# A four-layer metaformer on one core: the first routing of each expert layer placed inside the convolution ahead of it, row writes ahead, more buffers

## The chip, the cores and the metric

One core of a Trainium2 chip runs the whole program in one launch. The metric is the device time of an execution in microseconds (us), from its first to its last instruction with what lies around them; smaller is better.

## The reference, cut to what matters

`x` is 16 images of 64 channels and 16 x 16 places, 4096 tokens of 64 numbers in all. Four layers follow each other. Each adds a "convolution" of the normalised `x` to `x`, then an expert layer of the normalised tokens:

```
x = x + conv(layernorm_over_channels(x))
t = tokens(x);  t = t + experts(layernorm(t));  x = images(t)
```

The four convolutions are: 0, a projection whose result is replaced by the nearest of 1024 codes; 1, a windowed attention of 8 heads; 2, a sum over places weighted by the square of their cosine; 3, the like with a batch norm over all images. An expert layer is:

```
probs = softmax(t @ gate_w + gate_b); top2 = two largest
out = sum over experts e of weight[token, e] * (gelu(t @ W1[e] + b1[e]) @ W2[e] + b2[e])
```

Layers 0 and 3 have 8 experts of 128 inner columns, layer 1 has 8 of 64 (and adds the normalised tokens too), layer 2 has 16 gated experts of 128 (`silu(t @ w1) * (t @ w2)`). Layers 1 and 2 divide the two weights by their sum. Only two experts of a token have a weight, but all experts are computed for all tokens.

## The kernel before, in words

`X` holds all tokens in SBUF, 32 tiles of 128 tokens by 64. The engines TensorE (PE), ScalarE (ACT), VectorE (DVE), GpSimd (POOL) and the queue engine SyncE (SP) each run one program written out by hand, and wait for each other on semaphores. A convolution or an expert layer is one stage; `barrier` (L100) ends a stage on the four compute engines: each drains and waits for the other three. SyncE takes no part in barriers.

**Convolutions.** Convolution 0 (`c0_*`) takes eight groups of four tiles: TensorE's scores (`c0_scores`, L316), VectorE's `argmax` (L453), GpSimd's gather of codes by indirect DMA and its `add` (L508). Convolution 1 (`c1_*`) is a software pipeline over 16 images: `c1_slots` (L1106) goes through slots j = -4 to 18, and in each slot an engine does its steps, each for image j plus the step's lead. Convolutions 2 and 3 are loops over eight pairs of images, `turn` (L1423, L1590) and `second` (L1644, L1726); in them VectorE takes a pair's statistics (`ln_stats`, L119), GpSimd their inverse root (`ln_rstd`, L129), and VectorE or ScalarE goes on from there. All of a convolution's steps, and the weights' preparation (`prepare_pe`, `prepare_act`), stand ahead of the barrier; all of an expert layer's stand behind it.

**Expert layers** (`ffn_*`, L597 to L1096) work in four blocks ("supers") of 8 tiles, 1024 tokens, laid out as two halves of 512. Block by block comes the routing:

- `stats` on VectorE (L865), then `scale`, `centre`, `norm` on GpSimd (L1001 to L1020),
- `tokens`: four transposes on TensorE (L629) and a copy `xT` on ScalarE (L786),
- `logits`: eight matmuls (L638); `router` on VectorE (L870): bias, largest values, their indices, two comparisons; `exps` on ScalarE (L795),
- `combine` on VectorE (L895): the weights `cw`; `weights`: four transposes (L662) and a copy `cwT` (L799),
- SyncE writes `cwT` to DRAM as rows (L619), waits until that has landed, and reads each row back as a broadcast over partitions into a slot of `cwb` (`share`, L602).

The work itself goes in units, one per group of 128 inner columns: 8 units a block in layers 0 and 3 (G = 8), 4 in layer 1, 16 in layer 2. In layers 0 and 3 ("POST"), a unit is an up matmul (`first`, four matmuls of 512 columns at L688), two gelus (L824), a down matmul (`down`, four at L693), VectorE's weighing of the output (`weigh_outputs`, L946) and GpSimd's sum (`sum_outputs`, L1042). In layer 1 ("PRE"), VectorE and GpSimd each weigh one half of the gelu's result (L943, L1038) ahead of the down matmul, and a unit needs four broadcasts. In layer 2, GpSimd scales the inputs of the second up matmul by the weights (`scale_inputs`, L1022), so that matmul waits for a broadcast; VectorE multiplies silu and second up (`gate`, L927).

The steps of the later blocks are put between units: the table `LEADS` (L571) says how many units ahead of its block each step stands, and `due` (L579) lists the steps at unit i on each engine. At a layer's start block 0's routing stands alone, and block 1's follows at once where its lead reaches ahead of unit 0. TensorE's order for a unit in layers 0 and 3 is

```
for i in range(2, U):
    first(i + 2)
    extras(i, 2)
    down_apart(i)
```

There are 4 slots (2 pairs in layer 1), three inner buffers (`m.hid`), and the row write of a block stands in SyncE's queue behind all broadcasts of the block before. A broadcast into a slot waits until the slot's last user is done. At the end of a layer come `back` (four transposes, L647) and `add` (L918) of the last two blocks.

## Time and profile before

| what | us |
|---|---|
| median of three runs (least, greatest) | 1149.59 (1140.08, 1156.65) |
| the profiled execution | 1153.84 |
| its span, first to last instruction | 1152.1 |
| mean granted TensorE clock, share of full speed | 0.816 |
| TensorE matmuls busy | 905.9 (79%) |
| VectorE, ScalarE, GpSimd busy | 584.0, 440.5, 378.9 |
| on the chain that ended last | TensorE 59%, VectorE 18%, "issue" 10% |

A row of the timeline gives the start, the duration, the engine, the line, the operation with tile written and tiles read, the shape, and how many instructions are merged; the bracket at the end says how long the engine stood idle before and what it waited for.
### The profile page before, as it was taken

The numbers are of one execution on the slowest core, as the hardware profiler recorded it, in microseconds if no ns is written. First come the engines' busy times: TensorE is split into PE (matmuls) and PEld (weight loads), VectorE is DVE, ScalarE is ACT, GpSimd is POOL, SyncE is SP. The second block draws the span as 40 slices with busy tenths as digits, with TensorE's granted clock in tenths as the row PEclk, the third lists the DMA queues.
The fourth block names the chain that finished last, engine by engine and source line by source line (L and its number), as shares of the span: only waits on it lengthen the run. The fifth ranks groups of instructions, "written<-read, shape, count | busy, mean of one in ns | idle before, by whom it ended". The sixth has DMA issues, their size and how long they took to land.

```text
span 1152.1 us, 17924 instructions
## 1 busy us (share of the span) xinstructions
PE 905.9 (79%) x5919; PEld 437.7 (38%) x5919; DVE 584.0 (51%) x1956; ACT 440.5 (38%) x774; POOL 378.9 (33%) x455
## 2 busy tenths in 40 slices
PE   4676746896899999845868995699999977756896
PEld 1222222222567676632216773233333324541221
DVE  6978744542445554344536654456464455334543
ACT  2221125553344444323532322244344324645563
POOL 0334343545223232135231002445334421022543
PEclk9978768997589999966796555799999975766997
DMA  9300002330000000002330000322222200002332
GB/s 176 60 16 8 9 5 78 96 102 23 1 2 3 3 2 2 3 1 81 106 112 0 0 0 0 99 78 85 85 83 85 83 1 1 0 0 66 87 109 74
DMA packets 48776, 52.48 MB, mean 46 GB/s; under 512 B 18918, under 2 KB 27258, under 8 KB 48698
## 3 DMA queue, kind: packets, MB, share of 16 engines
q1 hardware_dynamic: 47674, 50.43, 15.9%
q0 software_dynamic: 1024, 1.05, 0.5%
q8 instruction: 44, 0.72, 0.3%
q14 instruction: 34, 0.28, 0.1%
HBM read 49.75 MB, written 1.70 MB: 45 GB/s over the span
## 4 chain that ended last, share of the span: by engine, by line
PE 59%; DVE 18%; issue 10%; ACT 5%; POOL 4%; DMA 1%; SPq 1%; DVEq 1%; POOLq 1%; ACTq 0%
PE ps L688 17%; PE ps L693 11%; PE ps L1163 4%; DVE best L457 2%; PE ps L328 2%; DVE code L461 2%; PE ps L1446 2%; PE ps L1208 2%; PE ps L1135 2%; PE ps L1158 2%; DVE stats L122 1%; PE ps L1576 1%; PE ps L642 1%; PE ps L1567 1%; PE ps L1419 1%
## 5 line engine op out<-in xcount | busy, mean ns | idle before, releaser
L693 PE MATMUL ps<-work,down 128*64 128x512 f32 x576 | 165.7, 656 | 25.6 <-DVE work L961 11.4
L688 PE MATMUL ps<-xT,wall 64*128 64x512 f32 x576 | 175.2, 692 | 0.8 <-ACT work L824 0.8
L935 DVE TENSOR_TENSOR work<-aq,ps 128x512 f32<-128x512 f32 x128 | 82.2, 683 | 105.9 <-PE ps L688 105.8
L824 ACT ACTIVATE work<-ps,b1t 128x512 f32<-128x512 f32 x160 | 101.0, 683 | 91.2 <-PE ps L688 90.9
L1031 POOL TENSOR_TENSOR work<-xT,cwb 128x512 f32<-128x512 f32 x64 | 81.7, 1276 | 119.1 <-PE ps L688 106.8
L819 ACT ACTIVATE aq<-ps 128x512 f32<-128x512 f32 x128 | 69.5, 594 | 128.9 <-PE ps L688 128.9
L1050 POOL TENSOR_TENSOR work<-work 128x512 f32<-128x512 f32 x56 | 71.2, 1272 | 79.2 <-DVE work L961 78.2
L688 PEld LDWEIGHTS ps<-xT,wall 64*128 64x128 f32 x576 | 54.9, 207 | 103.5 <-issue 100.8
L961 DVE SCALAR_TENSOR_TENSOR work<-ps,b1t,cwb 128x512 f32<-128x512 f32 x64 | 47.4, 749 | 77.9 <-PE ps L693 69.2
L688 PE MATMUL ps<-work,wall 64*128 64x512 f32 x256 | 74.2, 656 | 15.9 <-POOL work L1031 9.0
L693 PEld LDWEIGHTS ps<-work,down 128*64 128x64 f32 x576 | 30.2, 141 | 118.1 <-issue 48.5
L1003 POOL TENSOR_SCALAR veps<-mv 128x8 f32<-128x8 f32 x16 | 3.5, 219 | 164.7 <-DVE mv L125 164.5
L1312 DVE TENSOR_REDUCE maxr<-ps 128x4 f32<-128x640 f32 x32 | 26.4, 825 | 58.7 <-PE ps L1163 58.7
L1272 ACT ACTIVATE pt<-ps 128x864 f32<-128x864 f32 x32 | 28.5, 891 | 71.5 <-PE ps L1163 71.5
L505 POOL DMA_INDIRECT zq<-in_L_conv_emb_dram,code x32 | 31.4, 981 | 67.4 <-DVE code L461 62.1
L131 POOL TENSOR_SCALAR veps<-mv 128x4 f32<-128x4 f32 x24 | 6.9, 286 | 130.0 <-DVE mv L125 129.6
L1158 PE MATMUL ps<-sight 32*128 32x160 bf16 (+2 forms) x512 | 35.8, 243 | 15.6 <-issue 11.5
L122 DVE BATCH_NORM_STATS2 stats<-X 128x6 f32<-128x64 f32 (+1 forms) x224 | 32.2, 212 | 30.1 <-POOL xn L1016 21.8
L457 DVE MAX8 best<-ps 128x8 f32<-128x1024 f32 x32 | 39.3, 1227 | 14.7 <-PE ps L328 12.5
L688 PEld LDWEIGHTS ps<-work,wall 64*128 64x128 f32 x256 | 19.9, 188 | 68.5 <-POOL work L1031 50.0
L635 PE MATMUL ps<-ident,xn 128*128 128x128 f32 x64 | 13.6, 349 | 34.8 <-POOL xn L1016 34.8
L328 PE MATMUL ps<-mt,xa 128*128 128x512 bf16 x128 | 39.4, 438 | 0.0
(230 smaller groups left out, 1667.0 us busy)
## 6 DMA issues: line engine op xcount, KB each, us to landing
cwb<-weight_rows SPq DMA_DIRECT2D x320, 128.0 KB, 3.0
wall<-in_L_ffn_w_dram SPq DMA_DIRECT2D x4, 512.0 KB, 10.5
wall<-in_L_ffn_W_dram SPq DMA_DIRECT2D x4, 256.0 KB, 9.5
out_dram<-tokens SPq DMA_DIRECT2D x8, 128.0 KB, 1.7
tokens<-in_x_dram SPq DMA_DIRECT2D x1, 896.0 KB, 5.3
emb<-in_L_conv_emb_dram SPq DMA_DIRECT2D x2, 256.0 KB
down<-in_L_ffn_W_dram SPq DMA_DIRECT2D x2, 256.0 KB
down<-in_L_ffn_w_dram SPq DMA_DIRECT2D x1, 512.0 KB
```

The source lines that it names most:

```text
L328: ins = pe.matmul(m.ps[:, 2 * (j % 2) + k, :], z, codes[:, k * 512:(k + 1) * 512], start=(n == 0), stop=(n == len(passes) - 1))
L457: n = o.step(dve.max(m.best[:, j, :], sc))
L688: ins = pe.matmul(m.ps[:, bank + half, :], m.wall[r, at + g * P:at + (g + 1) * P], x[r, :], start=True, stop=True)
L693: ins = pe.matmul(m.ps[half * C:half * C + C, bank, :], m.down[l][:, n % G, :], m.hid[:, n % 3, half, :], start=start, stop=True, skip_gro ...
L819: act.activation(m.silu[:, n % 2, half, :], m.ps[:, 4 * (n % 2) + half, :], ACT.Silu).then_inc(s.f_silu, 1)
L824: act.activation(m.hid[:, n % 3, half, :], m.ps[:, 2 * (n % 2) + half, :], ACT.Gelu, bias=bias)\
L935: dve.tensor_tensor(m.hid[:, n % 3, half, :], m.silu[:, n % 2, half, :], m.ps[:, 2 + half, :], ALU.mult)\
L961: dve.scalar_tensor_tensor(y, m.ps[:, 4 + n % 2, :], b2, slot, ALU.add, ALU.mult).then_inc(s.f_hw, 1)
L1031: pool.tensor_tensor(m.xs[:, n % 2, :], m.xT[:, n // G % 2, :], slot, ALU.mult).then_inc(s.f_pw, 1)
L1050: pool.tensor_tensor(acc, acc, m.part[:, k % 2, :], ALU.add).then_inc(s.f_pw, 1)
L1158: pe.matmul(m.ps[:, h, at_of(g, h):at_of(g, h) + w], m.place[r, g, t * P:(t + 1) * P], m.unseen[r, g, lo:lo + w], start=True, stop=True)
L1163: ins = pe.matmul(m.ps[:, h, at_of(g, h):at_of(g, h) + w], fixed[r, i % RING, g, t * P:(t + 1) * P], moving[r, i % RING, g, lo:lo + w], st ...
```

## The change

The routing steps are taken out of `ffn_pe`, `ffn_act`, `ffn_dve` and `ffn_pool` into functions of their own, which the convolutions call too. They get buffers of their own (`fstats`, `fmv`, `fveps`, `frstd`, `fxc`, `fxn`), so that they don't meet the convolution's.

- Block 0's routing stands inside the convolution ahead of its layer: in convolution 0 around the last two groups, in convolution 1 in slots 12 to 17 (`also`), in convolutions 2 and 3 around the last two or three turns, which are peeled out of their loops. For layer 0 block 1's statistics, for layer 1 block 1's statistics and norm stand there too.
- The first statistics (and norm or inverse) of convolutions 1, 2 and 3 stand at the end of the layer ahead.
- Block 1's routing has unit numbers of its own (`SECOND`); the later blocks' leads are changed.
- Layers 0 and 3 take units by twos on TensorE: two ups, the steps due, two downs. There are four inner buffers instead of three.
- Six slots instead of four (three pairs in layer 1). The row write of the next block stands `ROWS_AHEAD` units ahead of the block's end in SyncE's queue; the wait for its landing stays at the block's start.
- `prepare_pe` and `prepare_act` stand inside convolution 0; some of its tiles (`emb`, `z_rest`, `xa`, `xb`) lie in tiles of convolution 1, which makes the room.

```diff
 # c0_pe
     turn(PAIRS - 3, 1)
+    prepare_pe(pe, nc, m, s)
     turn(PAIRS - 2, 0, 1)
-    turn(PAIRS - 1, 1, 0)
+    tokens, logits, weights = ffn_pe_routing(pe, m, s, 0)
+    c0_scores(pe, m, s, PAIRS - 1, 0, 1)
+    c0_scores(pe, m, s, PAIRS - 1, 1, 1)
+    pe.wait_ge(s.prepared, 1)
+    tokens(0)
+    c0_scores(pe, m, s, PAIRS - 1, 2, 1)
+    c0_scores(pe, m, s, PAIRS - 1, 3, 1)
+    pe.wait_ge(s.ld_up, 16 * UP_LOADS)
+    logits(0)
+    weights(0)
 # c0_act, at the end
+    tokens(0)
+    exps(0)
+    weights(0)
 # c0_dve
     turn(PAIRS - 3, 1)
+    stats, router, combine = ffn_dve_routing(dve, m, s, 0)
+    dve.wait_ge(s.c0_added, 2)
+    stats(0)
     turn(PAIRS - 2, 0, last=True)
     for j in range(PT):
         argmax(PAIRS - 1, j)
+    router(0)
+    combine(0)
+    dve.wait_ge(s.c0_added, 4)
+    stats(1)
 # c0_pool
     turn(PAIRS - 2, last=True)
+    scale, centre, norm = ffn_pool_norm(pool, m, s, 0)
+    scale(0)
+    centre(0)
+    norm(0)
     add(PAIRS - 2)
...
-SLOTS = 4
+SLOTS = 6
+HIDS = 4
...
 LEADS = {
-    4: dict(stats=12, scale=10, centre=9, norm=8, tokens=7, logits=6, router=6, exps=5, combine=4, weights=4, back=2, add=1),
-    8: dict(stats=17, scale=15, centre=14, norm=13, tokens=10, logits=9, router=8, exps=6, combine=5, weights=5, back=4, add=3),
-    16: dict(stats=32, scale=30, centre=28, norm=26, tokens=16, logits=15, router=14, exps=12, combine=11, back=13, add=12,
-             weights=6),
+    4: dict(stats=8, scale=7, centre=7, norm=6, tokens=5, logits=5, router=5, exps=4, combine=4, weights=3, back=2, add=1),
+    8: dict(stats=13, scale=12, centre=11, norm=10, tokens=9, logits=8, router=8, exps=7, combine=6, weights=5, back=4, add=3),
+    16: dict(stats=28, scale=27, centre=26, norm=25, tokens=18, logits=17, router=16, exps=14, combine=13, back=12, add=11,
+             weights=8),
 }
+SECOND = {
+    4: dict(tokens=0, logits=1, router=1, exps=2, combine=2, weights=3),
+    8: dict(tokens=3, logits=4, router=4, exps=5, combine=5, weights=6),
+    16: dict(tokens=3, logits=4, router=4, exps=5, combine=6, weights=8),
+}
+ROWS_AHEAD = {4: 1, 8: 1, 16: 2}
...
 # ffn_sync
-    for sb in range(SUPERS):
+    def write(sb):
         sp.wait_ge(s.f_cwt, S0 + sb + 1)
         sp.dma_start(m.rows[l, sb, 0:2 * E, :], m.cwT[0:2 * E, sb % 2, :]).then_inc(s.f_cwo, 16)
-        sp.wait_ge(s.f_cwo, 16 * (S0 + sb + 1))
-        for g in range(G):
-            share(sb * G + g)
+    write(0)
+    for n in range(U):
+        sb, g = divmod(n, G)
+        if g == G - ROWS_AHEAD[G] and sb + 1 < SUPERS:
+            write(sb + 1)
+        if g == 0:
+            sp.wait_ge(s.f_cwo, 16 * (S0 + sb + 1))
+        share(n)
 # ffn_pe
-    tokens(0)
-    logits(0)
     first(0)
     first(1)
+    if f["gated"]:
+        second(0)
     if POST[l]:
-        for i in range(2):
+        for i in range(0, U, 2):
             first(i + 2)
+            first(i + 3)
+            extras(i)
+            extras(i + 1)
             down_apart(i)
-        weights(0)
-        for i in range(2, U):
-            first(i + 2)
-            extras(i, 2)
-            down_apart(i)
+            down_apart(i + 1)
 # ffn_dve
-    stats(0)
-    stats(1)
-    router(0)
-    combine(0)
+    if l > 1:
+        stats(1)
...
+    if l + 1 < len(FFN):
+        dve.wait_ge(s.f_added, S0 + 1)
+        if l == 0:
+            c1_stats(dve, m, s, 0)
+            c1_stats(dve, m, s, 1)
+        elif l == 1:
+            c2_stats(dve, m, s, 0)
+        else:
+            c3_stats(dve, m, s, 0)
     add(SUPERS - 2)
     add(SUPERS - 1)
 # ffn_pool, ahead of the units (block 0 and 1 of all layers stood here)
     if f["gated"]:
         scale_inputs(0)
         scale_inputs(1)
+    if l != 1:
+        scale(1)
+        centre(1)
+        norm(1)
 # ffn_pool, behind the units
+    if l == 0:
+        c1_norm(pool, m, s, 0)
+        c1_norm(pool, m, s, 1)
+    elif l == 1:
+        c2_inverse(pool, m, s, 0)
+    elif l == 2:
+        c3_inverse(pool, m, s, 0)
 # c1_slots calls also(j) at the end of slot j: TensorE
+        if j == IMAGES - 2:
+            pe.wait_ge(s.c1_mc, IMAGES)
+            turn_tokens(0)
+        elif j == IMAGES - 1:
+            router_logits(0)
+        elif j == IMAGES + 1:
+            turn_weights(0)
 # VectorE
+        if j == IMAGES - 4:
+            dve.wait_ge(s.c1_added, 4)
+            router_stats(0)
+        elif j == IMAGES - 2:
+            dve.wait_ge(s.c1_added, 8)
+            router_stats(1)
+        elif j == IMAGES - 1:
+            router(0)
+        elif j == IMAGES:
+            combine(0)
 # c2_pe (c3_pe alike)
-    with pe.Fori(0, PAIRS - 1) as p:
+    with pe.Fori(0, PAIRS - 2) as p:
         turn(p, True)
+    turn_tokens, router_logits, turn_weights = ffn_pe_routing(pe, m, s, 2)
+    turn_tokens(0)
+    turn(PAIRS - 2, True)
+    router_logits(0)
     turn(PAIRS - 1, False)
+    turn_weights(0)
 # c2_dve (c3_dve alike)
-    stats(0)
     norm(0, True)
-    with o.turns(PAIRS - 1, 6) as p:
+    with o.turns(PAIRS - 3, 6) as p:
         turn(p, True)
+    router_stats, router, combine = ffn_dve_routing(dve, m, s, 2)
+    dve.wait_ge(s.c2_added, 3)
+    router_stats(0)
+    turn(PAIRS - 3, True)
+    turn(PAIRS - 2, True)
+    router(0)
+    combine(0)
     turn(PAIRS - 1, False)
 # c2_pool
+    with o.turns(PAIRS - 3, 1) as p:
+        inverse(p + 1)
+    scale, centre, norm = ffn_pool_norm(pool, m, s, 2)
+    scale(0)
+    centre(0)
+    norm(0)
+    inverse(PAIRS - 2)
+    inverse(PAIRS - 1)
```

ScalarE's and GpSimd's parts in convolution 1 stand in the same slots: ScalarE copies `xT` in slot 14, takes `exps` in slot 16 and `cwT` in slot 17; GpSimd norms block 0 in slot 12 and block 1 in slot 15. In convolution 3 GpSimd's norm stands at its program's end.

## Rows read from the trace of the kernel before

**Rows 1.** Windows by stage: layer 0, then convolution and layer in turn; columns as above.
```profile
156.10:270.80 114.70, 87.54 (x336) 27.81 (x336) 52.82 (x244) 57.16 (x85) 51.16 (x44) 0.85 0.25 75
270.80:498.40 227.60, 200.19 (x3168) 145.10 (x3168) 100.46 (x320) 92.96 (x193) 63.56 (x128) 0.89 0.01 2
498.40:600.40 102.00, 66.66 (x216) 22.55 (x216) 42.94 (x244) 39.31 (x57) 41.65 (x36) 0.70 0.26 84
600.40:702.05 101.65, 90.40 (x304) 67.96 (x304) 55.52 (x176) 24.96 (x48) 9.64 (x16) 0.55 0.00 0
702.05:936.50 234.45, 205.58 (x848) 68.40 (x848) 116.66 (x352) 88.46 (x153) 97.23 (x80) 0.93 0.24 73
936.50:1025.35 88.85, 60.31 (x354) 41.20 (x354) 41.01 (x144) 45.86 (x88) 10.38 (x18) 0.64 0.00 0
1025.35:1138.60 113.25, 86.84 (x336) 27.80 (x336) 52.81 (x244) 57.03 (x85) 51.19 (x44) 0.85 0.28 76
```

**Rows 2.** Timeline of layer 0: VectorE's start; TensorE's fourth down, a unit, a wait.
```profile
157.14 1.11 DVE L122 BATCH_NORM_STATS2 stats<-X 128x6 f32<-128x64 f32 x8 [4.83 <-POOLq L102]
...
193.31 1.98 PE L693 MATMUL ps<-work,down 128*64 128x512 f32 x4
...
201.14 0.66 PE L635 MATMUL ps<-ident,xn 128*128 128x128 f32 x4
...
203.79 1.06 PE L642 MATMUL ps<-wg,xT 128*128 128x16 f32 x8
204.79 1.08 PE L693 MATMUL ps<-work,down 128*64 128x512 f32 x4
205.79 1.13 PE L688 MATMUL ps<-xT,wall 64*128 64x512 f32 x4
...
239.84 0.60 PE L667 MATMUL ps<-ident,cw 128*16 128x128 f32 x4 [2.23 <-DVE cw L916]
```

**Rows 3.** Windows: layer 0's first routing step by step, and layer 2's first broadcast.
```profile
159.20:163.45 4.25, 0.00 (x0) 0.00 (x0) 0.00 (x1) 0.00 (x0) 3.96 (x4) 0.50 0.00 0
163.50:167.30 3.80, 3.00 (x14) 2.59 (x14) 1.70 (x16) 1.88 (x2) 1.78 (x2) 0.50 0.02 4
167.30:170.35 3.05, 3.05 (x8) 1.09 (x8) 2.88 (x30) 1.01 (x2) 2.14 (x3) 0.50 0.00 0
172.30:173.95 1.65, 1.65 (x8) 0.39 (x8) 0.00 (x0) 1.60 (x4) 0.00 (x0) 0.84 0.00 0
173.95:175.35 1.40, 1.40 (x8) 0.32 (x8) 1.18 (x6) 1.39 (x2) 0.00 (x0) 1.00 0.00 0
719.50:728.10 8.60, 1.04 (x4) 0.43 (x4) 0.00 (x0) 2.96 (x4) 1.27 (x2) 0.50 0.34 96
```

**Rows 4.** Timeline of layer 1: SyncE's broadcasts of first and last block, first down.
```profile
520.87 21.46 SPq L608 DMA_DIRECT2D cwb<-weight_rows  x16
...
538.80 1.98 PE L693 MATMUL ps<-work,down 128*64 128x512 f32 x4 [5.70 <-POOL work L1038]
...
582.43 10.06 SPq L608 DMA_DIRECT2D cwb<-weight_rows  x16
```

**Rows 5.** Timeline of layer 2, TensorE: its first down.
```profile
736.27 1.08 PE L693 MATMUL ps<-work,down 128*64 128x512 f32 x4
```

**Rows 6.** Timeline of layer 3, TensorE: its fourth down.
```profile
1061.95 1.98 PE L693 MATMUL ps<-work,down 128*64 128x512 f32 x4
```

**Rows 7.** Waits: TensorE in convolution 2; VectorE in convolution 3's second phase.
```profile
PE ps L1419 <- DVE pt L1508: 3.4, 7, 1.6
...
DVE pt L1731 <- ACT pt L1658: 12.9, 7, 1.9
```

**Rows 8.** Timeline of layer 1: a cast beside GpSimd, and one alone.
```profile
511.10 1.26 POOL L1020 TENSOR_TENSOR X<-X,xn 128x512 f32<-128x512 f32 x1
511.19 1.20 DVE L888 CAST topf<-topi 128x16 f32<-128x16 uint32 x1
...
527.26 0.17 DVE L888 CAST topf<-topi 128x16 f32<-128x16 uint32 x1
```

More of the change, by code:

```diff
@@ L660, in back, with extras @@
         ins.then_inc(s.f_bps, 1)
-    def weights(sb):
-        pe.wait_ge(s.f_cwd, S0 + sb + 1)
-        if f["gated"] and sb > 1:
-            pe.wait_ge(s.f_added, S0 + sb - 1)
-        for t in range(TQ):
-            ins = pe.transpose(m.ps[0:2 * E, 7, t * P:(t + 1) * P], m.cw[:, t * 2 * E:(t + 1) * 2 * E], m.ident[:])
-        ins.then_inc(s.f_cps, 1)
-    def extras(i, first_i):
-        for T, step in due(G, i, first_i, "tokens", "logits", "back", "weights"):
+    def extras(i):
+        for T, step in due(G, i, "tokens", "logits", "back", "weights"):
             if step == "tokens":
@@ L692, in down @@
         for half in range(2):
-            ins = pe.matmul(m.ps[half * C:half * C + C, bank, :], m.down[l][:, n % G, :], m.hid[:, n % 3, half, :],
+            ins = pe.matmul(m.ps[half * C:half * C + C, bank, :], m.down[l][:, n % G, :], m.hid[:, n % HIDS, half, :],
                             start=start, stop=True, skip_group_check=True)
@@ L916, in combine, with ffn_dve @@
         dve.tensor_tensor(cw, a, b, ALU.add).then_inc(s.f_cwd, 1)
+    return stats, router, combine
+def ffn_dve(dve, nc, m, s, l):
+    f = FFN[l]
+    G, U, S0 = GROUPS[l], UNITS[l], SUPERS * l
+    u0, g0, d0, p0 = UNITS_BEFORE[l], GELU_BEFORE[l], DVE_BEFORE[l], POOL_BEFORE[l]
+    stats, router, combine = ffn_dve_routing(dve, m, s, l)
     def add(sb):
@@ L963, in extras @@
     def extras(i):
-        for T, step in due(G, i, 0, "router", "add", "combine", "stats"):
+        for T, step in due(G, i, "router", "add", "combine", "stats"):
             if step == "router":
@@ L1103, in at_of, with c1_slots @@
     return 0 if g == 0 else NEAR
-def c1_slots(steps):
+def c1_slots(steps, also):
     for j in range(-4, IMAGES + 3):
@@ L1111, in c1_slots @@
                 step(j + lead)
+        also(j)
 def c1_pe(pe, nc, m, s):
@@ L1608, in c3_pe @@
     tokens(PAIRS)
-    with pe.Fori(0, PAIRS - 1) as r:
+    with pe.Fori(0, PAIRS - 2) as r:
         turn(r, True)
+    turn_tokens, router_logits, turn_weights = ffn_pe_routing(pe, m, s, 3)
+    turn_tokens(0)
+    turn(PAIRS - 2, True)
+    router_logits(0)
     turn(PAIRS - 1, False)
+    turn_weights(0)
 def c3_act(act, nc, m, s):
@@ L1740, in c3_dve, with c3_inverse @@
     inverse_norms(0)
-    with dve.Fori(0, PAIRS - 1) as r:
+    with dve.Fori(0, PAIRS - 3) as r:
         second(r, True)
+    router_stats, router, combine = ffn_dve_routing(dve, m, s, 3)
+    dve.wait_ge(s.c3_added, 3)
+    router_stats(0)
+    second(PAIRS - 3, True)
+    second(PAIRS - 2, True)
+    router(0)
+    combine(0)
     second(PAIRS - 1, False)
+def c3_inverse(pool, m, s, p):
+    wait_apart(pool, m, s.c3_mv, p + 1)
+    ln_rstd(pool, m.pool_order, m, PT, 1e-6, s.c3_rstd)
 def c3_pool(pool, nc, m, s):
     o = m.pool_order
-    with o.turns(PAIRS, 1) as p:
-        wait_apart(pool, m, s.c3_mv, p + 1)
-        ln_rstd(pool, o, m, PT, 1e-6, s.c3_rstd)
+    with o.turns(PAIRS - 1, 1) as p:
+        c3_inverse(pool, m, s, p + 1)
     pool.wait_ge(s.c3_bmv, 1)
```

309 lines of the change are left out of this document (191 added, 118 removed), and 2 rows, old and new, of the table SEMS.

## The prediction

> **What bounds the kernel now.** I read the page's slices first, then the busy time by stage, then the chain of waits at each seam between a convolution and the expert layer behind it, then TensorE's waits inside the layers.
>
> The stages [rows 1] show two kinds of stretch. In the steady part of an expert layer TensorE is the bound: in layer 0 a unit is one down and one up that start 1.00 and some 1.06 us apart, back to back [rows 2]. At each layer's start it idles or runs at half clock: layer 1 has 66.7 us of TensorE work in 102.0 us at a mean granted clock of 0.70 [rows 1]. The reason is one serial chain per layer, shown by its pieces for layer 0 [rows 3]: statistics 1.7 (1.9 with their gap), GpSimd norm 4.25, turning and logits 3.8, router 3.05, table load and exp 1.65, combine 1.4. Behind it come cwT, the row write, the broadcast and, in layer 2, the scaling: 8.6 us from the weight transposes to the scaled input (last row of [rows 3]), with 1.04 us of TensorE work.
>
> How long a layer takes to get going: layer 0's convolution ends at 156.1 and the fourth down (unit 3) starts at 193.31, 37.2 us [rows 1, 2]; layer 1's first down comes 40.4 us after 498.4 [rows 1, 4]; layer 2's 34.2 us after 702.05 [rows 1, 5]; layer 3's fourth at 1061.95, 36.6 us after 1025.35 [rows 1, 6].
>
> **The change part by part.** A profiled execution takes 1153.84 us (span 1152.1); the median of the runs is 1149.59, 4.25 lower. I sum against the first and take the same off the second.
>
> *First routing into the convolutions: what the convolutions pay.* Convolution 0 follows VectorE. It gets 1.9 us of statistics before its seventh group; the turning of the inputs waits some 0.7 us for GpSimd's norm, which stands between two groups of gathers there; behind the last argmax come router 3.05, combine 1.4 and the second statistics 1.9, 6.3 us, of which 3.8 lies beside the last gathers (VectorE now idles 4.83 us up to 157.14, so it is done at 152.3 and GpSimd at 156.1, [rows 2]). With drains: end at 161.4, **+5.3**.
> Convolution 1 is bound by TensorE (200 of 227.6 us, [rows 1]), VectorE has room until the last three slots. There the logits (about 0.7), the router before the last images' sums (2.3 of its 3.05) and the combine before the last additions (1.4 and some 0.6 for what layer 1 has more) are on the path: **+5.0**. Bounds 0 (the waits there hide all) and 11 (both statistics and norms too).
> Convolution 2: TensorE waits for VectorE's diagonal in seven turns, 3.4 us with the longest 1.6 [rows 7], a fraction in each of the others, so that chain has no slack. Statistics (1.9) and GpSimd's norm (4.25, ahead of the next inverse in GpSimd's queue) delay it by 6.1 less the 1.2 that overlaps the next statistics, 4.9; turning 1.0 and logits 1.9 at half clock; router and combine before the last turn another 0.95: **+8.75**. Bounds 3 (TensorE's work alone) and 14.
> Convolution 3, second phase: VectorE waits 1.9 us a turn for ScalarE [rows 7], which takes the statistics; turning and its copy hold the next turn 2.4, exp and router hold the last 3.8, **+6.4** with 0.2 left of the statistics. Bounds 2 and 10.
> The statistics and inverse of the next convolution's first pair at the end of layers 1 and 2 take **2.6** off convolutions 2 and 3 each; the like for convolution 1 moves as much into GpSimd's tail as it takes away: 0.
>
> *What layers 0 and 3 gain.* After the barrier four ups run (two at 2.0, as slow as the down at 193.31, two at about 1.5), the last held by the gelus, until 7.1; then at the fast rows two downs 2.0, two ups 2.1, the turning 0.6, one down 1.0: the fourth down starts 12.7 us after the barrier. The row at 193.31 has three things behind it that this has not: logits 1.0, weights 0.6, and a wait of about 1.2 for the combine. So 15.5 us against 37.2 and 36.6; layer 3's barrier waits 1.45 us for cwT. **-21.7** and **-19.7**. The broadcast is no limit: written about 1 us before the barrier in layer 0, it lands some 5 us behind it, ahead of the first down at 7.1.
>
> *Units by twos, four inner buffers, new leads.* TensorE's work per unit stays. Each block after the second waits for its combine, the last 2.23 us [rows 2]; in the new order logits and weights have two downs and two ups (4.1) between them, and VectorE needs 3.05 for the router, two weighings and the combine some 3.3 more, so 2.3 stays. **0**; bounds -6 and +6 for both layers.
>
> *Layer 1: rows ahead, three pairs of slots.* A unit takes four broadcasts; with nothing in the way 16 are issued in 10.06 us, 2.5 a unit [rows 4]. From the convolution's end: cwT 0.8 and row write 1.6, so the broadcasts start at 2.4. The write for the second block now stands in SyncE's queue ahead of the first block's last broadcasts and waits for cwT, which follows the router and combine (5.3, some 0.9 of it layer 1's longer combine) behind the second unit: 19.6 after the first broadcast, and the fourth down at 26.2. Then blocks of 12 and 12.5 (10.06 of issue, and router, combine and statistics in VectorE's queue ahead of weighings), 10.5 for the last, 1.0 for the down, 2.9 for the end: 67.5 against 102.0, **-34.5**. Bounds: 62 if all blocks go at the broadcasts' rate; 79 if they keep the 3.9 us a unit of now (538.80 to the stage's end less 2.9, for 15, [rows 1, 4]).
>
> *Layer 2.* From the last convolution matmul the 8.6 us chain, then second up 2, the next second up and a first up 5.8 with their waits: first down at 16.4, 16.0 after the convolution's end against 34.2. The second block's turning, done before that now, comes later (0.9): **-17.3**. From the first down to the stage's end 64 units take 3.1 us each [rows 1, 5], unchanged.
>
> Six slots elsewhere: 1.25 us of broadcast issue a unit against 2.06 and 3.1, hidden before and after: 0.
>
> Sum: 5.3 + 5.0 + 8.75 - 2.6 + 6.4 - 2.6 - 21.7 - 19.7 - 34.5 - 17.3 = -73.05. 1153.84 becomes 1080.8, the median **1076.5**.
>
> **A rule against it.** GpSimd norms now run beside VectorE's work in the convolutions. A cast of 0.17 us took 1.20 when it met a GpSimd instruction of 1.26 [rows 8]. The Trainium skill, "SBUF — State Buffer", section "Who interferes with whom", says that the two engines share a port pair which one holds for a whole instruction while the other blocks; the trace agrees with that. By it alone, four norm instructions a layer could each block one VectorE instruction for a microsecond, 16 us in all, and the sum would be 1092; it also says that instructions with one SBUF input outside the fast modes do not meet GpSimd.
>
> **The rivals.**
> *Layer 1 stays on its wait (1104).* If every block, not the first alone, holds its last broadcasts behind the write, blocks take 26 instead of 12: 95 us, +27.5. For it: SyncE issues in order, and the broadcasts of its first block took 21.46 us to issue with such waits [rows 4]. Against: later blocks have their routing ahead by leads.
> *The convolutions hide nearly all (1054).* Layer 1 at 62, convolution 1 at 0, 2 and 3 at their low bounds, 0 at 3.6: -22. For it: the idle time of VectorE and GpSimd in [rows 1]. Against: the waits of [rows 7].
> *The routing does not overlap (1130).* The change would not do what it says: in-order queues make each convolution longer by the whole chain, 20 us a layer instead of the 25 charged in all, +54. Against: VectorE is busy 41 to 100 us in stages of 89 to 228.
> *The clock (slower, 1262).* Convolution 2 runs at 0.55 with TensorE busy 90 of 102 us [rows 1]; a down at that level takes 1.98 instead of 1.08 [rows 2, 4], and layer 2's 205.6 us of TensorE work [rows 1] would near double. If it stayed there, entered with hardly a pause, 64 units would each take some 2.9 more, +186. From 25 such units on the gain is gone, from 33 it is 2% slower. Against: layer 2 ran at 0.93 behind the same convolution [rows 1]. The Trainium skill, "TensorE: Matmul & The Clock Gate", section "HAM oscillation — how this bites in real kernels", says that idle gaps send the clock back to the lower level; by that rule fewer gaps help, and the down at 193.31, slow behind a wait, agrees.
>
> **How the numbers follow.** Forecast 0.75, layer 1 on its wait 0.09, all hidden 0.08, no overlap 0.05, clock 0.03. The forecast's own bounds (layer 1 -5.5 to +11.5, convolutions -17 to +17, layers 0 and 3 -9 to +15, layer 2 +-4) do not all fall one way: 1048 to 1110, which takes in the first two rivals. Two per cent, 23 us, is about what a measurement of this kernel can tell from no change, so faster means under 1126.6: 0.75 + 0.09 + 0.08 = 0.92; same 0.05; slower 0.03.
>
> **What would show it.** Right: downs of layers 0 and 3 start within 9 us of the barrier, layer 1 ends some 67 us after its convolution, layer 2's first down comes 16 us after it; convolutions longer by 5, 5, 6 and 4 net. Wrong: SyncE's write in layer 1 waiting over 15 us in the second or third block; a convolution longer by over 12; a stretch of layer 2 at 0.50. The forecast fails if the convolutions' added time passes 40 us, or layer 1 stays over 85.

## The result and the profile after

The changed kernel takes 1123.48 us (median of 10 runs, 1113.44 to 1131.53) against 1153.17 us (10 runs, 1140.08 to 1161.45): a ratio of 0.975, 95% interval 0.970 to 0.980. It takes less time, as forecast, but by 2.5% in place of 6.4%, and 1123 lies outside the range of 1048 to 1110. The interval's upper end, 0.9802, lies just past the 2% that the forecast asks of "faster", so whether the gain passes 2% stays open. The profiled execution took 1118.11 us, its span 1116.2: 35.9 us less than before, where the terms of the prediction add up to 72.95 (it says 73.05, a slip that changes nothing).

The windows of the changed kernel by stage, in the order and with the columns of [rows 1], convolution 0 ahead and the output behind:

```profile
0.00:165.10 165.10, 111.96 (x357) 38.44 (x357) 126.88 (x293) 33.07 (x60) 58.30 (x93) 0.85 0.28 48
165.10:267.70 102.60, 78.94 (x320) 27.25 (x320) 45.00 (x186) 52.05 (x81) 52.16 (x52) 0.88 0.27 84
267.70:496.75 229.05, 202.60 (x3184) 147.33 (x3184) 106.96 (x384) 94.34 (x196) 69.03 (x126) 0.89 0.01 2
496.75:583.90 87.15, 61.67 (x200) 20.13 (x200) 34.16 (x180) 35.55 (x53) 33.14 (x28) 0.75 0.30 98
583.90:689.55 105.65, 90.04 (x320) 68.09 (x320) 61.05 (x223) 27.87 (x52) 12.34 (x18) 0.57 0.00 0
689.55:910.40 220.85, 204.10 (x832) 65.53 (x832) 107.95 (x305) 84.56 (x149) 94.38 (x78) 0.96 0.26 78
910.40:1002.30 91.90, 64.40 (x370) 44.43 (x370) 45.59 (x187) 48.23 (x92) 14.10 (x20) 0.62 0.00 0
1002.30:1102.70 100.40, 81.57 (x320) 28.84 (x320) 45.77 (x192) 52.23 (x81) 47.15 (x40) 0.86 0.29 86
```

Read each length against [rows 1] (convolution 0 was 156.1):

| stage | predicted, us | measured, us |
|---|---|---|
| convolution 0 | +5.3 | +9.0 |
| layer 0 | -21.7 | -12.1 |
| convolution 1 | +5.0 | +1.5 |
| layer 1 | -34.5 | -14.9 |
| convolution 2 | +6.2 | +4.0 |
| layer 2 | -17.3 | -13.6 |
| convolution 3 | +3.8 | +3.1 |
| layer 3 | -19.7 | -12.9 |

The convolutions together paid 17.6 us where 20.3 were charged. The miss lies in the expert layers: 19.6 us in layer 1, 9.6 and 6.8 in layers 0 and 3, 3.7 in layer 2. In layer 1 TensorE still has only 61.67 us of work in 87.15.

The timeline of TensorE in the changed kernel, in order of time: the turning in convolution 0; layer 0's first downs and three waits; layer 1's fourth and sixth down; layer 2's first down and a second up; layer 3's first downs.

```profile
149.62 0.63 PE L696 MATMUL ps<-ident,fxn 128*128 128x128 f32 x4 [3.33 <-POOL fxn L1098]
...
172.37 1.94 PE L766 MATMUL ps<-work,down 128*64 128x512 f32 x8
...
191.35 1.12 PE L696 MATMUL ps<-ident,fxn 128*128 128x128 f32 x4 [2.45 <-POOL fxn L1098]
192.39 3.64 PE L766 MATMUL ps<-work,down 128*64 128x512 f32 x8
...
205.45 0.60 PE L714 MATMUL ps<-ident,cw 128*16 128x128 f32 x4 [2.72 <-DVE cw L983]
...
219.19 0.66 PE L696 MATMUL ps<-ident,fxn 128*128 128x128 f32 x4 [3.30 <-POOL fxn L1098]
...
526.97 1.98 PE L766 MATMUL ps<-work,down 128*64 128x512 f32 x4 [2.90 <-POOL work L1129]
...
543.13 1.98 PE L766 MATMUL ps<-work,down 128*64 128x512 f32 x4 [6.66 <-POOL work L1129]
...
703.21 1.67 PE L766 MATMUL ps<-work,down 128*64 128x512 f32 x4
...
725.78 2.08 PE L761 MATMUL ps<-work,wall 64*128 64x512 f32 x4 [4.68 <-POOL work L1122]
...
1011.11 2.18 PE L766 MATMUL ps<-work,down 128*64 128x512 f32 x8
```

The layers do start early: the first downs of layers 0 and 3 come 7.3 and 8.8 us after the barrier, layer 2's 13.7 us after its convolution, against 34.2 [rows 5]. What is new are the waits in brackets behind the start. TensorE waits for the norm (`fxn`) between units of layer 0, which it did not before (there it waited once, at the layer's start), and the two downs after the first such wait take 3.64 us in place of 1.94. And it waits 6.66 and 4.68 us for GpSimd in layers 1 and 2. The timeline of GpSimd tells what GpSimd did then (its weighing at 541.40 is what the sixth down waited for):

```profile
537.60 0.54 POOL L1085 TENSOR_SCALAR fveps<-fmv 128x8 f32<-128x8 f32 x1 [7.75 <-DVE fmv L932]
...
541.40 1.59 POOL L1129 TENSOR_TENSOR work<-work,cwb 128x512 f32<-128x512 f32 x1
...
722.46 0.20 POOL L1085 TENSOR_SCALAR fveps<-fmv 128x8 f32<-128x8 f32 x1 [9.21 <-DVE fmv L932]
```

GpSimd stood idle for 7.75 us in front of the last block's `scale`, and for 9.21 us in layer 2, with the weighing and the input scaling of the next units behind it. VectorE's timeline shows why the statistics came late:

```profile
533.65 0.22 DVE L965 TENSOR_REDUCE sums<-ex 128x8 f32<-128x64 f32 x1 [3.25 <-ACT ex L863]
...
535.59 0.23 DVE L983 TENSOR_TENSOR cw<-hit 128x64 f32<-128x64 f32 x1
535.73 1.10 DVE L929 BATCH_NORM_STATS2 fstats<-X 128x6 f32<-128x64 f32 x8
```

The fourth block's statistics need nothing of the third block's weights, but stand behind its `combine`, which waits 3.25 us for ScalarE's exp. With the new leads (stats 8, scale 7) GpSimd reaches `scale` one unit later and has to sit this out. In layer 2 the statistics stand behind the second block's router in the same way.

### The profile page after: what moved, and what is told of

The parts are those of the page before. It is cut to its first block, busy times and chain, and to the rows that moved or that the text cites. A ratio compares the mean times of both kernels' runs of the same rounds, so it can differ in the third digit from the quotient of the medians.

```text
span 1116.2 us, 17807 instructions
## 1 busy us (share of the span) xinstructions
PE 900.6 (81%) x5919; PEld 442.4 (40%) x5919; DVE 575.8 (52%) x1956; ACT 431.0 (39%) x768; POOL 380.6 (34%) x455
## 4 chain that ended last, share of the span: by engine, by line
PE 60%; DVE 19%; issue 8%; POOL 6%; ACT 3%; SPq 2%; DMA 1%; POOLq 0%; DVEq 0%; ACTq 0%
PE ps L761 15%; PE ps L766 10%; PE ps L1262 4%; PE ps L328 3%; DVE code L477 2%; PE ps L1307 2%; DVE best L473 2%; PE ps L1601 2%; PE ps L1234 2%; PE ps L1257 2%; PE ps L1574 1%; PE ps L1330 1%; POOL work L1141 1%; PE ps L1318 1%; PE ps L1583 1%
## 5 line engine op out<-in xcount | busy, mean ns | idle before, releaser
L761 PE MATMUL ps<-xT,wall 64*128 64x512 f32 x576 | 165.2, 673 | 6.3 <-ACT work L899 3.5
L899 ACT ACTIVATE work<-ps,b1t 128x512 f32<-128x512 f32 x160 | 98.0, 687 | 85.3 <-PE ps L761 85.2
L1141 POOL TENSOR_TENSOR work<-work 128x512 f32<-128x512 f32 x56 | 71.0, 1269 | 97.6 <-DVE work L1037 93.4
L766 PEld LDWEIGHTS ps<-work,down 128*64 128x64 f32 x576 | 33.8, 145 | 106.6 <-issue 52.1
L328 PE MATMUL ps<-mt,ak 128*128 128x512 bf16 x192 | 61.4, 469 | 0.0
L473 DVE MAX8 best<-ps 128x8 f32<-128x1024 f32 x32 | 39.3, 1229 | 19.6 <-PE ps L328 19.4
L1129 POOL TENSOR_TENSOR work<-work,cwb 128x512 f32<-128x512 f32 x16 | 20.5, 1286 | 58.5 <-DMA cwb<-weight_rows 51.8
L477 DVE FIND_INDEX8 code<-best,ps 128x8 uint32<-128x1024 f32 x32 | 39.1, 1223 | 0.0
L1262 PE MATMUL ps<-ak,aq 32*128 32x160 f32 (+2 forms) x512 | 38.0, 352 | 0.0
```

The costliest lines, as they stand in the source:

```text
L328: ins = pe.matmul(m.ps[:, 2 * (j % 2) + k, :], z, codes[:, k * 512:(k + 1) * 512], start=(n == 0), stop=(n == len(passes) - 1))
L473: n = o.step(dve.max(m.best[:, j, :], sc))
L477: dve.max_index(m.code[:, j, :], m.best[:, j, :], sc).then_inc(s.c0_read, 1)
L761: ins = pe.matmul(m.ps[:, bank + half, :], m.wall[r, at + g * P:at + (g + 1) * P], x[r, :], start=True, stop=True)
L766: ins = pe.matmul(m.ps[half * C:half * C + C, bank, :], m.down[l][:, n % G, :], m.hid[:, n % HIDS, half, :], start=start, stop=True, skip_ ...
L899: act.activation(m.hid[:, n % HIDS, half, :], m.ps[:, 2 * (n % 2) + half, :], ACT.Gelu, bias=bias)\
```

## The experiments

Three theories were set against each other. *Theory 1*: a step now stands one unit behind the step that it needs on another engine, and the in-order queues pass its wait on to the units. *Theory 2*: units by twos cost the time in layers 0 and 3. *Theory 3*: SyncE's row write ahead holds layer 1's broadcasts. Edits in different stages don't meet, since a barrier ends each stage (the clock apart), so a kernel can carry one per stage. Lengths are from the first instruction behind a barrier to the first behind the next (layer 3: to the output's first transpose, 0.6 later than in the windows above), one profiled execution each:

| run | layer 0 | layer 1 | layer 2 | layer 3 | convolution 1 |
|---|---|---|---|---|---|
| changed kernel | 102.6 | 87.3 | 221.0 | 101.0 | 229.1 |
| e1 statistics early | 99.8 | 83.0 | 216.4 | 97.3 | 229.2 |
| e2 rows late | 102.3 | 86.3 | 221.5 | 100.8 | 230.1 |
| e3 by ones | 90.9 | 89.4 | 221.4 | 88.0 | 224.8 |
| e4 weights late | 97.2 | 88.6 | 221.6 | 92.8 | 226.3 |
| e5 odd between | 97.6 | 80.0 | 216.5 | 93.6 | 226.3 |
| e6 old buffers | 93.9 | 88.3 | 221.7 | 90.0 | 230.0 |
| e7 combination | 91.0 | 81.6 | 216.0 | 89.6 | 240.2 |
| e8 no chain | 103.9 | 83.2 | 221.4 | 100.9 | 229.9 |
| e9 second combination | 88.3 | 75.5 | 216.2 | 85.4 | 230.7 |
| e10 the same, rows ahead | 88.2 | 80.0 | 216.0 | 86.4 | 239.6 |
| e11 by ones, again | 93.1 | 89.0 | 221.8 | 89.6 | 231.1 |

Where a run leaves a layer's code as in the changed kernel, that layer shows the scatter: layer 0 102.6 and 103.9, layer 1 87.3 to 89.4, layer 2 221.0 to 221.8, layer 3 100.9 and 101.0. The same code by ones (e3 and e11) scatters more: 90.9 and 93.1 in layer 0, 88.0 and 89.6 in layer 3.

**e1, statistics early.**

```diff
-    8: dict(stats=13, scale=12, centre=11, norm=10, tokens=9, logits=8, router=8, exps=7, combine=6, weights=5, back=4, add=3),
-    16: dict(stats=28, scale=27, centre=26, norm=25, tokens=18, logits=17, router=16, exps=14, combine=13, back=12, add=11,
+    8: dict(stats=15, scale=13, centre=12, norm=11, tokens=9, logits=8, router=8, exps=7, combine=6, weights=5, back=4, add=3),
+    16: dict(stats=30, scale=27, centre=26, norm=25, tokens=18, logits=17, router=16, exps=14, combine=13, back=12, add=11,
...
+EARLY = {(4, 3): dict(stats=10)}
...
-    return second + [(T, step) for T in range(2, SUPERS) for step in steps if T * G - LEADS[G][step] == i]
+    return second + [(T, step) for T in range(2, SUPERS) for step in steps if T * G - EARLY.get((G, T), {}).get(step, LEADS[G][step]) == i]
```

> The statistics of the later blocks stand earlier on VectorE: two units in layers 0 to 3 (in layer 1 those of the last block alone), and in layers 0 and 3 GpSimd's scale, centre and norm one unit earlier too. Theory 1 (a step now stands one unit behind the step that it waits for on another engine, and in-order queues hand that wait on to the units): layers 0 and 3 lose the two waits of TensorE for the norm (5.8 and 5.4 us) and the half-clock downs behind them, 6 to 9 us each; layer 2 loses the waits of 4.68 and 1.45 us behind GpSimd's scale, 5 to 6 us; layer 1 gets its sixth down some 6 us earlier and ends 5 to 7 us earlier; 22 to 31 us in all. Theory 2 (units by twos cost the time in layers 0 and 3): these two stay within 1.5 us. Theory 3 (SyncE's row write ahead holds layer 1's broadcasts): layer 1 stays within 1.5 us.

Layer 2 lost 4.6 us and layer 1 4.3, more than their scatter and somewhat less than theory 1 said; no `scale` waits for statistics there any more. Layers 0 and 3 lost only 2.8 and 3.7: the waits for the norm shrank to 0.54 us in layer 0 and 1.74 in layer 3, but two of TensorE's three waits for the combine grew to some 4.4 us, their sum from 8.4 to 11.6 in each layer. Theory 1 holds for layers 1 and 2 and falls short in layers 0 and 3.

**e2, rows late.**

```diff
-        if g == G - ROWS_AHEAD[G] and sb + 1 < SUPERS:
-            write(sb + 1)
         if g == 0:
+            if sb:
+                write(sb)
             sp.wait_ge(s.f_cwo, 16 * (S0 + sb + 1))
```

> SyncE's row write of each later block stands at the block's start again, behind all broadcasts of the block before. Theory 3 (the write ahead holds broadcasts of layer 1 behind the wait for cwT): layer 1 ends 5 us or more earlier, as the last unit's broadcasts no longer wait. Theory 1 (the wait sits in VectorE's and GpSimd's queues): layer 1 changes by -3 to +6 us, as the last unit's broadcasts go earlier and the next block's are no sooner. Both: layers 0, 2 and 3 within 1.5 us, since six slots keep SyncE five units ahead there.

Layer 1 took 86.3 us, 1 to 3 less than the four runs with its code unchanged, not 5, and those four lie 2.1 apart. In the changed kernel the place of the row write alone does not hold layer 1 (e10 comes back to it).

**e3, by ones.**

```diff
 # layers 0 and 3, TensorE
-        for i in range(0, U, 2):
+        for i in range(U):
             first(i + 2)
-            first(i + 3)
             extras(i)
-            extras(i + 1)
             down_apart(i)
-            down_apart(i + 1)
 # convolution 0, TensorE: the last group
-    pe.wait_ge(s.prepared, 1)
-    tokens(0)
     c0_scores(pe, m, s, PAIRS - 1, 2, 1)
     c0_scores(pe, m, s, PAIRS - 1, 3, 1)
+    pe.wait_ge(s.prepared, 1)
+    tokens(0)
```

> Two edits in stages that don't meet. Layers 0 and 3: TensorE takes units by ones again (one up, the steps due, one down), with the new leads and four inner buffers kept. Theory 2 (by twos costs the time): each of the two layers 5 us or more shorter. Theory 1 (the leads cost it): within 3 us of the changed kernel. Convolution 0: the turning of the first routing's inputs stands behind the last scores. If TensorE's wait of 3.33 us for GpSimd's norm is what holds VectorE 3.74 us ahead of its argmax, the convolution is 2 to 4 us shorter; if not, within 1 us.

In layers 0 and 3 theory 2 holds: with these leads, units by twos cost the time. The windows of this kernel's layers 0 and 3:

```profile
166.30:257.20 90.90, 76.94 (x320) 23.36 (x320) 43.04 (x184) 52.96 (x80) 52.06 (x52) 0.95 0.29 94
...
985.50:1073.50 88.00, 77.17 (x320) 23.39 (x320) 44.68 (x193) 53.01 (x81) 47.06 (x40) 0.97 0.31 98
```

They are 11.7 and 13.0 us shorter than by twos. TensorE's waits in layer 0, first by twos (the changed kernel), then by ones; the columns are sum, times, longest:

```profile
PE ps L714 <- DVE cw L983: 8.4, 3, 2.9
PE ps L696 <- POOL fxn L1098: 5.8, 2, 3.3
```

```profile
PE ps L714 <- DVE cw L980: 3.4, 3, 2.8
...
PE ps L696 <- POOL fxn L1095: 2.0, 2, 1.6
```

14.2 us of waits became 5.4. Most of the rest is the clock, granted at 0.95 and 0.97 in place of 0.88 and 0.86 (TensorE's busy time is 2.0 and 4.4 us less for the same matmuls). In convolution 0 the time from the last group's first argmax to the end fell from 20.9 to 16.7 us, where before the change it was 14.3: TensorE's wait of 3.33 us for GpSimd's norm did hold VectorE's argmax. The row of VectorE in the changed kernel behind that wait:

```profile
153.24 1.23 DVE L473 MAX8 best<-ps 128x8 f32<-128x1024 f32 x1 [3.74 <-PE ps L328]
```

e11 is the same kernel again, timed.

> The kernel with units by ones once more, timed, since its one look had the shortest convolution 1 of all (224.8 us, others up to 240). Stages that follow their own code come back: layers 0 and 3 at 91 and 88 us within 1.5; layer 1 at 87 to 90, layer 2 at 221 to 222. Convolutions scatter by some us each. Median 1085 to 1105 us.

It took 1092.43 us (1080.15 to 1105.99), a ratio to the kernel before of 0.946 (0.938 to 0.954). The profiled execution was the slowest of the four; layer 0 missed its bound by 0.6 us, layer 3 by 0.1, layers 1 and 2 came back. TensorE's waits in layer 0 are those of e3, but its clock is 0.92 and its busy time 79.1 us, as in the changed kernel: so the gain in layer 0 is 9.5 us from the waits in either execution and some 2 more in e3 from its clock. In layer 3 it is 11.4 and 13.0.

**e4, weights late.** One lead in layers 0 and 3: `weights=5` becomes `weights=3`.

> Layers 0 and 3: TensorE's and ScalarE's weights of the third and fourth block stand two units later (lead 3 in place of 5). Theory 1: the waits for the combine in these two blocks (2.7 us each, two a layer) and the half-clock downs behind them (3.6 in place of 1.94 us) go, 6 to 9 us a layer. Rival: the row write and the first broadcast (about 4.6 us together) come too late then, VectorE waits for a broadcast instead and the layers stay within 2 us or get longer.

5.4 and 8.2 us less, layer 0 a little short of the 6 expected: the two waits for the combine went, but one wait for the norm grew from 3.30 to 4.97 us in layer 0. As in e1, the wait that is taken away comes back in part at the next step of the same chain.

**e5, odd between.** The changed order of layers 0 and 3, but the odd unit's steps between the downs; layers 1 and 2 with e1's statistics, and layer 1's exps one unit earlier.

```diff
             extras(i)
-            extras(i + 1)
             down_apart(i)
+            extras(i + 1)
             down_apart(i + 1)
...
-    4: dict(stats=8, scale=7, centre=7, norm=6, tokens=5, logits=5, router=5, exps=4, combine=4, weights=3, back=2, add=1),
+    4: dict(stats=8, scale=7, centre=7, norm=6, tokens=5, logits=5, router=5, exps=5, combine=4, weights=3, back=2, add=1),
...
-    4: dict(tokens=0, logits=1, router=1, exps=2, combine=2, weights=3),
+    4: dict(tokens=0, logits=1, router=1, exps=1, combine=2, weights=3),
```

> Layers 0 and 3, leads as changed, two ups ahead of two downs as changed, but the steps due at the odd unit stand between the two downs in place of ahead of both. Theory 2a (by twos costs because a step due at an odd unit, the weights at lead 5 and the norm's turning at lead 9, is drawn one down ahead, so that TensorE meets it too soon): most of the 11.5 and 13 us that by ones gave comes back, layers of 91 to 95 and 89 to 92 us. Theory 2b (ups and downs in pairs cost by themselves, through the two banks and two weighings of a pair): the layers stay at 100 to 103 and 98 to 101 us. Layer 1, with the last block's statistics early as in the first experiment: the exps one unit earlier on ScalarE (ahead of the gelus of the unit after), where TensorE waited 4.5 us for the combine: 4 to 8 us less than 83.0. Rival (the broadcasts' issue bounds the layer): within 1.5 us of 83.0. Layer 2 as in the first experiment, 216 to 217 us.

Layers 0 and 3 came to 97.6 and 93.6, between the two expectations: of the 11.7 and 13.0 us, 5.0 and 7.4 are that a step due at an odd unit is drawn one down ahead. The other half stays with the pairing of ups and downs, which no run takes apart further (2.3 and 1.5 us of it are TensorE's busy time, which moves with the clock). Layer 1 lost 3.0 us more, short of 4.

**e6, old buffers.** `SLOTS = 4`, `HIDS = 3` and two pairs of slots in layer 1, on the kernel of e3 without its edit in convolution 0.

> The buffers of before: four slots (two pairs in layer 1), three inner buffers; units by ones, and leads and row writes ahead as changed. If six slots and four inner buffers give nothing in layers 0, 2 and 3, as I predicted: layers 0 and 3 within 1.5 us of the run with units by ones (91.0 and 88.0 us), layer 2 within 1.5 us of the changed kernel (221.0). If they carry part of the gain, these layers are 2 us or more longer each. Layer 1: two pairs let SyncE go one unit ahead less; if the broadcasts bound it, 5 us or more above the changed kernel's 87.3; if the routing's chain does, within 2.5 us.

Layers 0 and 3 at 93.9 and 90.0 us stand 3.0 and 2.0 above e3, by their length more than I allowed. But TensorE's waits there are nearly the same (in layer 0 3.4 us for the combine and 1.6 for the norm), and its busy time for the same matmuls is 3.4 and 2.8 us longer at a granted clock of 0.92 and 0.94 in place of 0.95 and 0.97: that is the whole difference. e11, which has the new buffers, settles it. Layer 0 by ones with the old buffers (e6), then with the new ones (e11):

```profile
165.90:259.80 93.90, 80.34 (x320) 24.29 (x320) 43.06 (x184) 52.97 (x81) 52.01 (x52) 0.92 0.28 91
```

```profile
168.80:261.90 93.10, 79.14 (x320) 23.85 (x320) 43.08 (x184) 52.97 (x80) 52.07 (x52) 0.92 0.30 92
```

At the same clock they differ by 0.8 us, in layer 3 by 0.4. Layers 1 and 2 are within their scatter. No gain of the buffers shows in layers 1 and 2, nor in layers 0 and 3 by ones; by twos, as the change has them, the old buffers were not run.

**e7, combination.**

```diff
-    8: dict(tokens=3, logits=4, router=4, exps=5, combine=5, weights=6),
+    8: dict(tokens=1, logits=2, router=2, exps=3, combine=4, weights=6),
...
-EARLY = {(4, 3): dict(stats=10)}
+EARLY = {(4, 3): dict(stats=10, scale=8, centre=8, norm=7, tokens=6, logits=6, router=6)}
```

> All that helped, put together: units by ones, earlier statistics, exps of layer 1 one unit earlier, turning of convolution 0 behind the last scores; new here: layers 0 and 3 take the second block's turning and logits two units earlier (the weights stay), and layer 1 takes the last block's norm, turning, logits and router one unit earlier. By theory 1 TensorE's waits for the combine of the second block (2.8 us) and for the norms (2.0) go: layers 0 and 3 at 86 to 89 and 83 to 86 us; layer 1 at 70 to 77; layer 2 at 216 to 217; execution 1054 to 1068 us. If layer 1's time is the broadcasts' alone, it stays above 80.

The execution took 1094.41 us, layer 1 81.6, layers 0 and 3 91.0 and 89.6: all miss, and the sign of the rival that layer 1's time is the broadcasts' (over 80) came; e9 answers it. Some 11 us of the first miss are convolution 1, 240.2 us in place of 229 (see the last section). In layers 0 and 3 the wait of 2.8 us for the second block's combine went, but the third block's came instead (2.12 us). Layer 1's third block tells something else. Its combine on VectorE took 6.1 us, where VectorE's queue had 2.1 in the changed kernel, instruction by instruction:

```profile
530.10 1.43 DVE L976 TENSOR_TENSOR hit<-hit,prob 128x64 f32<-128x64 f32 x2
531.57 1.19 DVE L983 TENSOR_TENSOR cw<-hit 128x64 f32<-128x64 f32 x1
```

The last one took 0.23 us at 535.59 in the changed kernel. GpSimd's norm and weighings ran beside it.

**e8, no chain.**

```diff
-        rows = m.rows[l, n // G]
+        rows = m.rows[l, 0 if l == 1 else n // G]
...
     for n in range(U):
         sb, g = divmod(n, G)
-        if g == G - ROWS_AHEAD[G] and sb + 1 < SUPERS:
+        if l != 1 and g == G - ROWS_AHEAD[G] and sb + 1 < SUPERS:
             write(sb + 1)
-        if g == 0:
+        if g == 0 and (l != 1 or sb == 0):
             sp.wait_ge(s.f_cwo, 16 * (S0 + sb + 1))
         share(n)
+        if l == 1 and g == G - 1 and sb:
+            write(sb)
```

> The changed kernel, but layer 1's broadcasts of all blocks read the first block's rows, so that SyncE never waits for a later block's cwT; the later row writes stand behind their block's broadcasts. (Layer 1's second to fourth block are weighed with the first block's weights.) Theory 1b (layer 1's blocks are bound by the chain from one block's cwT through turning, logits, router, exps and combine to the next block's cwT, some 15 to 18 us against 10 us of broadcasts, because SyncE's write waits at its end): layer 1 falls from 87.3 to 62 to 72 us. Rival (VectorE's and GpSimd's queues, or the broadcasts' issue, hold the units whatever SyncE does): it stays above 80. All other stages as in the changed kernel.

83.2 us: what the rival said, and my theory at that point falls. SyncE and GpSimd in layer 1 of this kernel:

```profile
503.45 35.03 SPq L658 DMA_DIRECT2D cwb<-weight_rows  x32
```

```profile
542.26 0.54 POOL L1087 TENSOR_SCALAR fveps<-fmv 128x8 f32<-128x8 f32 x1 [17.96 <-DVE fmv L934]
```

SyncE issued 32 broadcasts, those of eight units, by 538.5, but GpSimd sat 17.96 us in front of the last block's `scale`. So with SyncE's wait gone the wait of theory 1 still holds the layer. Nor is that wait the only limit, since e1 took just it away and gave 4.3 us: taking either away by itself gives some 4 us.

**e9, second combination.** e7 with the row write of layer 1 at the block's start (as e2), its last block's norm in GpSimd's idle stretch, and `weights=4` in layers 0 and 3.

```diff
-EARLY = {(4, 3): dict(stats=10, scale=8, centre=8, norm=7, tokens=6, logits=6, router=6)}
+EARLY = {(4, 3): dict(stats=11, scale=9, centre=9, norm=9, tokens=6, logits=6, router=6)}
```

> The combination before, and in layer 1: the row write at the block's start again (so the last unit's broadcasts go ahead of it and the router behind its weighing isn't held), and the last block's norm on GpSimd in its idle stretch ahead of the second block, where it meets neither router nor combine on VectorE (in the combination before these took 4.0 and 6.1 us beside it, against 3.1 and 2.1 us without); in layers 0 and 3 the weights one unit later. Theory 1b: layer 1 at 70 to 76 us in place of 81.5, with the third block's router and combine at 3.1 and 2.2 us each. If the port isn't the cause of the longer combine, layer 1 stays at 78 to 82. Layers 0 and 3: the waits of 2.1 and 0.3 us for the combine go, 0 to 3 us each. Ratio to the kernel before 0.92 to 0.95.

Timed, 1083.25 us (1075.46 to 1093.69), a ratio to the kernel before of 0.942 (0.934 to 0.950): the shortest of the kernels timed. Layer 1 took 75.5 us, so the broadcasts' issue alone did not hold it above 80; layers 0 and 3 took 88.3 and 85.4, 2.7 and 4.2 less than in e7 where 0 to 3 was expected. The third block's router and combine took 3.0 and 3.1 us, the second 0.9 over what was expected. This kernel's layer 1 and its SyncE there:

```profile
485.20:560.70 75.50, 61.39 (x200) 20.40 (x200) 35.77 (x180) 35.22 (x53) 32.84 (x28) 0.76 0.37 114
```

```profile
485.31 0.31 SPq L672 DMA_DIRECT2D weight_rows<-cwT  x1
...
510.47 0.31 SPq L672 DMA_DIRECT2D weight_rows<-cwT  x1
...
523.84 0.31 SPq L672 DMA_DIRECT2D weight_rows<-cwT  x1
...
541.01 0.32 SPq L672 DMA_DIRECT2D weight_rows<-cwT  x1
```

From write to write 25.2, 13.4 and 17.2 us, and 19.8 to the layer's end at 560.8.

**e10, the same with the rows ahead.** `ROWS_AHEAD[4]` is 1 again.

> The second combination with layer 1's row write one unit ahead again, so that only the place of the last block's norm tells layer 1 from the first combination (81.5 us) and only the write tells it from the second (75.4 us). If the norm beside the router and combine was the cost, layer 1 comes to 75 to 78 us; if the write ahead of the last unit's broadcasts was, it stays at 79 to 82. All other stages as in the second combination, but for the convolutions' scatter.

```profile
491.40:571.40 80.00, 60.26 (x200) 19.75 (x200) 37.30 (x180) 35.25 (x52) 32.64 (x28) 0.76 0.32 107
```

80.0 us: with the queue waits out of the way, the row write ahead costs 4.5 us. The norm's place gave 1.6 (81.6 to 80.0), less than the 2.1 by which layer 1 scatters, so no cost of it in the layer's time is shown. Behind the last write stand 20 broadcasts instead of 16, and the layer ends 23.2 us after it instead of 19.8. So theory 3 does not show in the changed kernel, and does once the other waits are gone.

## Why the prediction was wrong, step by step

*Right.* The layers' starts: first downs 7.3 and 8.8 us after the barrier (forecast: within 9), layer 2's 13.7 us after its convolution (16). What the convolutions pay: 17.6 us for 20.3, but this sum is near partly by luck. Convolution 1's +1.5 leaves out a 4.2 us wait that moved into layer 0's tail, as predicted (its own part is 5.7 for 5.0), and convolution 0 paid 9.0 for 5.3. Convolution 2's +4.0 for 6.2 is known to some 4 us only: with the same code it took 102.5 to 106.1 us in these runs. The buffers' 0 holds where e6 tried it. The second block's first weights in layer 1 came about as forecast (row write 23.5 us after the convolution, forecast 22.0).

*Convolution 0, +5.3, measured +9.0.* The step that failed is "the turning of the inputs waits some 0.7 us for GpSimd's norm". TensorE waited 3.33 us there and VectorE's argmax behind it 3.74; with the turning behind the last scores (e3) the stretch from the last group's first argmax to the end fell by 4.2 us.

*Layer 1, -34.5, measured -14.9: the largest miss, 19.6 us.* The step that failed is "then blocks of 12 and 12.5 (10.06 of issue, and router, combine and statistics in VectorE's queue ahead of weighings)". The fourth down came 30.2 us after the convolution (the sum puts it at 28.6: 26.2 behind broadcasts that start at 2.4), but from there unit 7's took 25.8 us, not 12, and unit 11's 16.9, not 12.5; the last block's 10.3 was as forecast. These differences are the 19.6. I counted how long VectorE's steps take, not whom they keep waiting: statistics behind a combine that waits for an exp, GpSimd's scale in front of a weighing, and then TensorE's down. By experiment, one execution each and in this order: 4.3 us (e1) for that wait, 3.0 for the earlier exps (e5), 4.5 for the row write ahead (e10 to e9), which I had booked as a gain. Of the rest, some 8 us to 67.5, the runs show where it stands (25.2 us to the second write, 17.2 to the last), but not its cause; that stays open. The rival "layer 1 stays on its wait" (95 us in the layer) named SyncE. In the changed kernel a later row write gave some 1 us (e2) and no wait for rows at all 4 (e8), not the 27.5 that it charged. Its sign, a wait of over 15 us ahead of a write, did not come, while the forecast's own sign of failure, a layer 1 of over 85 us, did. SyncE in layer 1 of the changed kernel, where 14.4 and 12.7 us between the last broadcast and a write are the longest:

```profile
498.42 7.48 SPq L658 DMA_DIRECT2D cwb<-weight_rows  x12
520.30 0.31 SPq L669 DMA_DIRECT2D weight_rows<-cwT  x1
520.65 10.73 SPq L658 DMA_DIRECT2D cwb<-weight_rows  x16
537.12 0.31 SPq L669 DMA_DIRECT2D weight_rows<-cwT  x1
537.47 12.91 SPq L658 DMA_DIRECT2D cwb<-weight_rows  x16
563.09 0.32 SPq L669 DMA_DIRECT2D weight_rows<-cwT  x1
```

*Units by twos and new leads, 0, bounds -6 and +6.* This is the step that failed in layers 0 and 3: they cost 9.5 to 11.7 and 11.4 to 13.0 us beside units by ones (e11 and e3), outside those bounds. Against the forecast the misses are 9.6 us in layer 0, of which 4.8 are its longer tail (from the last down's end to the next stage 9.2 us, before it 4.4), given back in convolution 1, and 6.8 in layer 3: by twos takes these and what by ones would have gained beyond the forecast. I weighed only the wait for the combine, and that came nearly as forecast: 2.8 us a block for 2.3. The wait for the norm was not in my list at all. Before, norm stood three units ahead of the turning (13 and 10); now it stands one (10 and 9), and by twos draws the turning one down ahead: 5.8 us in layer 0, 5.4 in layer 3, with downs at half clock behind (granted at 0.51 from 192.39 to 195.96, at 1.00 from there to 198).

*Layer 2, -17.3, measured -13.6.* The start came 2.3 us better than forecast; the stretch from the first down to the end grew by 7.0 us (207.2 from 200.2, [rows 1, 5]) where I put 0.9. 4.6 of it went with the wait of 9.21 us in GpSimd's queue (e1). What is left there is longer time of TensorE, 2.5 us in e1: the second block's turning (0.66), which stood ahead of the first down before, and mostly matmuls at the lower clock (granted 0.53 from 719.41 to 723 of e1) behind a wait of 2.40 us.

*The rule against it.* The two engines do hold each other up: in e7 a combine of 2.1 us took 6.1 beside GpSimd. The Trainium skill, "SBUF — State Buffer", section "Who interferes with whom", says that a VectorE instruction with two SBUF inputs contends with a GpSimd instruction that reads SBUF; the two rows of e7 agree (1.19 for 0.23 us). But by that rule alone the convolutions would have paid 16 us more, and they paid less than forecast; in layer 1, where e7 shows the contention, taking the norm away gave 1.6 us, within that layer's scatter.

*The clock.* Layer 2 as a whole ran at 0.96, but not at the upper level throughout: behind TensorE's wait of 4.68 us it was granted 0.50 from 725.78 to 731.4, and from 733 on 1.00. So the sign named for the clock rival came, for 5.6 us; the rival itself, a layer that stays at the lower level, did not.

*The other rivals.* "The routing does not overlap" names the nearest time (1130), but not the mechanism: the convolutions would have paid some 80 us and paid 17.6. "The convolutions hide nearly all" falls with the same figure.
